# Turning unit genes and the second layer norm by transposing transfers, with the normalized tile and the inverse moved to ScalarE

## The diff under test

- ghat and gh2 are turned by `dma_start_transpose` from SyncE's queue, straight from SBUF into R1; TensorE's transposes of both and ScalarE's copies of both go. The second layer norm is stored as it is (xnd), and each block of 512 tokens is turned on the way back into SBUF, so TensorE's transposes and ScalarE's copies of that tile go too.
- The normalized tile is written by ScalarE (Identity with scale and bias) in place of VectorE, which now only makes the bias. The inverse is an Ln and an Exp on ScalarE in place of a scale and a reciprocal on VectorE.
- At the start ScalarE waits only for its constants, and TensorE for the identity; the gene bias is spread over the partitions by a matmul instead of a broadcast load; the output bias is loaded at tile 6; GpSimd's queue issues Wv and Wo after Wg has landed.
- In attention the load of xr is issued ahead of the store of x2.

```diff
 def sync_program(sp):
     sp.dma_start(out=xa[0][:], in_=xin[0:128, :]).then_inc(s_x[0], 16)
+    sp.dma_start(out=con_sb[:], in_=constsI[:]).then_inc(s_con, 16)
+    sp.dma_start(out=ident_sb[:], in_=identb[:]).then_inc(s_id, 16)
+    sp.dma_start(out=bgB[0:1, :], in_=bgo[0:1, :]).then_inc(s_bg, 16)
+    sp.dma_start(out=onesf_sb[:], in_=onesf[:]).then_inc(s_bg, 16)
+    sp.dma_start(out=xa[1][:], in_=xin[128:256, :]).then_inc(s_x[1], 16)
     for dst, src in CST:
         sp.dma_start(out=dst[:], in_=src[:]).then_inc(s_cst, 16)
-    sp.dma_start(out=xa[1][:], in_=xin[128:256, :]).then_inc(s_x[1], 16)
-    sp.dma_start(out=bgB[:], in_=bass.AP(bgo, 0, [[0, 128], [1, D]])).then_inc(s_bg, 16)
-    sp.dma_start(out=cvec[:], in_=bass.AP(bgo, D, [[0, 128], [1, D]])).then_inc(s_bo, 16)
-    for t in range(2, NT):
-        sp.wait_ge(s_xn, t - 1)
-        sp.dma_start(out=xa[t % 2][:], in_=xin[128 * t:128 * (t + 1), :]
-                     ).then_inc(s_x[t % 2], 16)
+    for t in range(NT + 2):
+        if t + 2 < NT:
+            sp.wait_ge(s_xn, t + 1)
+            sp.dma_start(out=xa[t % 2][:], in_=xin[128 * (t + 2):128 * (t + 3), :]
+                         ).then_inc(s_x[t % 2], 16)
+        if t == 6:
+            sp.dma_start(out=cvec[:], in_=bass.AP(bgo, D, [[0, 128], [1, D]])
+                         ).then_inc(s_bo, 16)
+        if 1 <= t <= NT:
+            q = t - 1
+            sp.wait_ge(s_gh, q + 1)
+            sp.dma_start_transpose(out=turned(q, False), in_=ghat[q % 3][:]
+                                   ).then_inc(s_tg[q % 3], 16)
+        if t >= 2:
+            q = t - 2
+            sp.wait_ge(s_g2, q + 1)
+            sp.dma_start_transpose(out=turned(q, True), in_=gh2[q % 2][:]
+                                   ).then_inc(s_tg2[q % 2], 16)
...
-        sp.dma_start(out=xT2[b % 2][:].rearrange("p (t k) -> p t k", t=4),
-                     in_=xtd[4 * b:4 * b + 4, :, :].rearrange("t p k -> p t k")
-                     ).then_inc(s_xT2[b % 2], 16)
+        sp.dma_start_transpose(out=xT2[b % 2][:].rearrange("p (c q) -> p c q", c=NC),
+                               in_=xnd[512 * b:512 * b + 512, :]
+                               ).then_inc(s_xT2[b % 2], 16)
...
 def gpsimd_program(gp):
     for nh in range(2):
         load_cols(wg_sb, wgT, nh, s_wg[nh])
+    gp.wait_ge(s_wg[1], 16)
     for nh in range(2):
         load_cols(wv_sb, wvT, nh, s_wv[nh])
...
 def tensor_program(te):
-    te.wait_ge(s_cst, N_CST)
+    te.wait_ge(s_id, 16)
     turn_x(0)
+    te.wait_ge(s_bg, 32)
+    for nh in range(2):
+        mm = te.matmul(bank(4 + nh), onesf_sb[0:1, :], bgB[0:1, 512 * nh:512 * nh + 512],
+                       start=True, stop=True)
+    mm.then_inc(s_bm, 1)
...
-                turn(psT[1], ghat[q % 3]).then_inc(s_trh, 1)
...
-                turn(psT[1], gh2[q % 2]).then_inc(s_trh, 1)
...
+            if p == 0:
+                for t in range(qa, qa + 2):
+                    wait_turned(te, t, False)
+                    wait_turned(te, t, True)
...
-            tt = at_step(d, 9)
-            if tt is not None:
-                te.wait_ge(s_x2n, tt + 1)
-                te.wait_ge(s_x2, min(2 * NT, 2 * tt + 4))
-                turn(psT[1], x2n).then_inc(s_t2, 1)
...
 def vector_program(ve):
-    def normed(t):
+    def shift(t):
+        m = mv[:, 2 * (t % 4):2 * (t % 4) + 1]
         ve.wait_ge(s_rs, t + 1)
-        if t >= 2:
-            ve.wait_ge(s_trx, t - 1)
-        ve.tensor_scalar(xn[t % 2][:], xa[t % 2][:], mv[:, 2 * (t % 4):2 * (t % 4) + 1],
-                         rstd[:, t % 4:t % 4 + 1], ALU.subtract, ALU.mult).then_inc(s_xn, 1)
+        ve.scalar_tensor_tensor(m, m, -1.0, rstd[:, t % 4:t % 4 + 1], ALU.mult, ALU.mult
+                                ).then_inc(s_nm, 1)
...
-                ve.tensor_scalar(den1[:], gene[:], 1.0 / (2 * T), 1.0, ALU.mult, ALU.add
-                                 ).then_inc(s_de, 1)
-                ve.wait_ge(s_de, q + 1)
-                ve.reciprocal(inv_sb[:, H * q:H * (q + 1)], den1[:]).then_inc(s_inv, 1)
...
                 if t >= 3:
                     ve.wait_ge(s_W, 2 * (t - 1))
                     ve.wait_ge(s_g2, t - 2)
+                    wait_turned(ve, t - 3, False)
...
 def scalar_program(sc):
-    sc.wait_ge(s_cst, N_CST)
+    sc.wait_ge(s_con, 16)
...
+    def normed(t):
+        sc.wait_ge(s_nm, t + 1)
+        if t >= 2:
+            sc.wait_ge(s_trx, t - 1)
+        sc.activation(xn[t % 2][:], xa[t % 2][:], AF.Identity,
+                      bias=mv[:, 2 * (t % 4):2 * (t % 4) + 1], scale=rstd[:, t % 4:t % 4 + 1]
+                      ).then_inc(s_xn, 1)
...
-                out_h("g", t - 1)
+                sc.activation(ln, gene[:, 16 * (q % 2):16 * (q % 2) + 16], AF.Ln, bias=1.0
+                              ).then_inc(s_li, 1)
+                sc.wait_ge(s_li, q + 1)
+                sc.activation(inv_sb[:, H * q:H * (q + 1)], ln, AF.Exp, scale=-1.0
+                              ).then_inc(s_inv, 1)
...
-                out_h("g2", t - 2)
+            if t + 2 < NT:
+                normed(t + 2)
```

More of the change, by code:

```diff
@@ L93, in build_core @@
     lnq = at("lnq", o + 512, 16, F32)
-    gene = at("gene", o + 576, 16, F32)
-    den1 = at("den1", o + 640, 16, F32)
+    gene = at("gene", o + 576, 32, F32)
     isum = at("isum", o + 704, 16, F32)
@@ L104, in build_core @@
     w64_sb = at("w64_sb", 4864, 128, BF16)
-    o = 5120
+    bandm = at("bandm", 5120, 256, BF16)
+    lni = at("lni", 5632, 32, F32)
+    o = 5760
     bvrep = at("bvrep", o, 1024, BF16)
@@ L154, in build_core @@
     rec = at("rec", w + 2 * KB, 512, F32)
-    x2n = at("x2n", w + 4 * KB, 1024, BF16)
-    xt2 = [at(f"xt2{i}", w + 6 * KB * i, 1024, BF16) for i in range(2)]
+    x2n = [at(f"x2n{i}", w + 4 * KB + 2 * KB * i, 1024, BF16) for i in range(2)]
     ob = [at(f"ob{i}", w + 2 * KB * i, 512, F32) for i in range(3)]
@@ L164, in build_core @@
     esb = contextlib.ExitStack()
-    psT = [esb.enter_context(nc.psum_tensor(f"psT{i}", [128, 1024], BF16)) for i in range(2)]
+    psT = esb.enter_context(nc.psum_tensor("psT", [128, 1024], BF16))
     esb.close()
@@ L174, in build_core @@
     YB = [4, 0]
-    s_cst, s_bg, s_bo = sem("cst"), sem("bg"), sem("bo")
+    s_con, s_cst, s_bg, s_bo = sem("con"), sem("cst"), sem("bg"), sem("bo")
+    s_bm, s_bb = sem("bm"), sem("bb")
     s_wg = [sem("wg0"), sem("wg1")]
@@ L185, in build_core @@
     s_G, s_g, s_sq, s_ssq = sem("G"), sem("g"), sem("sq"), sem("ssq")
+    s_nm, s_id, s_bs, s_li = sem("nm"), sem("id"), sem("bs"), sem("li")
     s_lq, s_rq, s_gh = sem("lq"), sem("rq"), sem("gh")
-    s_W, s_pw, s_ge, s_de, s_inv = sem("W"), sem("pw"), sem("ge"), sem("de"), sem("inv")
-    s_g2, s_trh, s_hT = sem("g2"), sem("trh"), sem("hT")
+    s_W, s_pw, s_ge, s_inv, s_g2 = sem("W"), sem("pw"), sem("ge"), sem("inv"), sem("g2")
+    s_tg = [sem(f"tg{i}") for i in range(3)]
+    s_tg2 = [sem(f"tg2{i}") for i in range(2)]
     s_V, s_vev, s_bvr = sem("V"), sem("vev"), sem("bvr")
@@ L256, in shares, with wait_turned @@
         return ap[:, :, 128:512] if u < 8 else ap
[L259 to L270, removed]
+    def wait_turned(engine, t, second):
+        if second:
+            engine.wait_ge(s_tg2[t % 2], 16 * (t // 2 + 1))
+        else:
+            engine.wait_ge(s_tg[t % 3], 16 * (t // 3 + 1))
+    NB = 2 * (NT - 1) + 8 + 1
     def o_chunk(d):
@@ L324, in sync_program, with store_x2n @@
         sp.wait_ge(s_inv, NT)
-        sp.wait_ge(s_trh, len(HT))
+        for t in range(NT - 3, NT):
+            wait_turned(sp, t, False)
+        for t in range(NT - 2, NT):
+            wait_turned(sp, t, True)
         load_xr(0)
         load_xr(1)
+        def store_x2n(tt):
+            sp.wait_ge(s_x2n, tt + 1)
+            sp.dma_start(out=xnd[128 * tt:128 * (tt + 1), :], in_=x2n[tt % 2][:]
+                         ).then_inc(s_xst[tt % 2], 16)
         for tt in range(NT):
             sp.wait_ge(s_x2, 2 * tt + 2)
+            if tt + 2 < NT:
+                load_xr(tt + 2)
             sp.dma_start(out=x2d[128 * tt:128 * (tt + 1), :], in_=x2[tt % 2][:]
                          ).then_inc(s_x2st[tt % 2], 16)
-            if tt + 2 < NT:
-                load_xr(tt + 2)
             if tt >= 1:
-                sp.wait_ge(s_xt2, tt)
-                sp.dma_start(out=xtd[tt - 1, :, :], in_=xt2[(tt - 1) % 2][:]
-                             ).then_inc(s_xst[(tt - 1) % 2], 16)
+                store_x2n(tt - 1)
             if tt == 6:
                 load_xT2(0)
-        sp.wait_ge(s_xt2, NT)
-        sp.dma_start(out=xtd[NT - 1, :, :], in_=xt2[(NT - 1) % 2][:]
-                     ).then_inc(s_xst[(NT - 1) % 2], 16)
+        store_x2n(NT - 1)
         load_xT2(1)
@@ L419, in turn_x @@
                 te.wait_ge(s_xT, t)
-            turn(psT[0], xn[t % 2]).then_inc(s_trx, 1)
+            for c in range(NC):
+                mm = te.transpose(psT[:, 128 * c:128 * c + 128],
```

(93 more changed lines are left out.)

23 lines of the change are left out of this document (7 added, 16 removed).

## The program it belongs to

```
x = x + attn(layernorm(x))                    # layer 0
x = x + ffn(layernorm(x))

attn:  g = x @ Wg.T + bg;  v = x @ Wv.T + bv          # 16 heads of 64
       corr = (g . g^T) / (|g||g|^T + 1e-8), masked to j <= i, j >= i - 128
       corr = (corr + 1) / 2
       denom = mean_j(corr) + 0.5
       fitness = 1 / (denom * sum_i(1 / denom))
       out = softmax(corr * fitness, masked) @ v;  out @ Wo.T + bo
ffn:   h = relu(x @ W_fc.T)^2;  y = h @ W_proj.T
       out = (spikes of y over 5 leaky steps) / 5
```

## Where the time went without the edit

| what | value |
|---|---|
| median of three runs | 820.61 us (818.62 to 822.11) |
| the profiled execution's own time; its span | 819.11 us; 818.0 us (slowest core; cores 804.1 to 818.0) |
| busy: PE, PEld, DVE, ACT, POOL | 738.5, 358.0, 483.9, 282.4, 43.0 us |
| first ScalarE instruction / first gene matmul / its second half | 17.46 / 25.09 / 31.25 us |
| gene stage, one tile (69.20 to 78.40 us): PE, DVE, ACT busy | 9.20, 8.55, 5.55 of 9.20 us |
| DMA share 0 to 12, 12 to 24, 24 to 35 us | 0.83, 1.06, 1.10 |
| DMA share 60 to 120, 120 to 180 us | 0.20, 0.09 |
| DMA share 260 to 330, 330 to 400 us | 0.84, 0.81 |
| share of the span in the chain that ended last | PE 77%, DMA 9%, DVE 6%, issue 4%, ACT 3% |

### Profiler output for the unedited kernel

The page is one execution under the profiler, slowest core; times in us unless marked ns, Lnnn a source line. Parts: engine busy times, 40 slices in busy tenths (PEclk is TensorE's granted clock), DMA queues, the critical chain, the costliest instruction groups (busy, mean ns, idle before and its releaser), DMA issues.

```text
span 818.0 us, 13181 instructions; the slowest of 8 cores (804.1 to 818.0 us)
## 1 busy us (share of the span) xinstructions
PE 738.5 (90%) x4544; PEld 358.0 (44%) x4544; DVE 483.9 (59%) x761; ACT 282.4 (35%) x449; POOL 43.0 (5%) x37
## 2 busy tenths in 40 slices
PE   0569999988899596998999999999999999999996
PEld 0235555543455253544444444444444444444442
DVE  0399999973698485765434664326563256643357
ACT  0246556645678484843420013300033200233000
POOL 2011121121000000000000000000000000000000
PEclk9989999999899797999999999999999999999998
DMA  9992111002969679794911220012210011200021
GB/s 167 201 168 74 54 52 52 28 0 66 156 181 192 196 165 255 171 277 97 261 53 30 74 81 23 1 52 65 91 52 0 1 52 65 91 0 1 14 91 52
DMA packets 30112, 75.71 MB, mean 93 GB/s; under 512 B 2912, under 2 KB 7136, under 8 KB 29024
## 3 DMA queue, kind: packets, MB, share of 16 engines
q1 hardware_dynamic: 19536, 51.80, 19.3%
q0 software_dynamic: 10512, 23.07, 18.3%
HBM read 76.96 MB, written 20.97 MB: 120 GB/s over the span
## 4 chain that ended last, share of the span: by engine, by line
PE 77%; DMA 9%; DVE 6%; issue 4%; ACT 3%; DVEq 0%; POOL 0%; SPq 0%; ACTq 0%; POOLq 0%
PE ps L552 27%; PE ps L576 25%; PE ps L429 7%; PE ps L444 6%; DMA xr<-xin 5%; DMA wg_sb<-wgT 3%; PE ps L601 3%; PE psT L412 3%; ACT e L893 2%; DVE cnt L808 1%; PE ps L526 1%; DVE x L748 1%; DVE pvT L759 1%; PE ps L456 1%; PE ps L459 1%
## 5 line engine op out<-in xcount | busy, mean ns | idle before, releaser
L899 ACT ACTIVATE frb<-ps 128x512 f32<-128x512 f32 x128 | 76.4, 597 | 312.7 <-PE ps L552 297.6
L733 DVE TENSOR_TENSOR hA<-frb 128x512 bf16<-128x512 f32 x96 | 64.8, 690 | 78.7 <-ACT frb L899 78.7
L808 DVE SCALAR_TENSOR_TENSOR cnt<-ps,cnt 128x512 bf16<-128x512 f32 x128 | 88.5, 692 | 16.1 <-DVE cnt L803 5.7
L576 PE MATMUL ps<-wpB,hA 128*128 128x512 bf16 x384 | 85.7, 379 | 0.0
L803 DVE TENSOR_SCALAR cnt<-ps 128x512 bf16<-128x512 f32 x32 | 22.0, 687 | 94.3 <-PE ps L576 94.3
L444 PE MATMUL ps<-wg_sb,xnT 128*128 128x512 bf16 x256 | 62.4, 399 | 6.1 <-ACT xnT L848 3.2
L552 PE MATMUL ps<-xT2a,wfcA 128*128 128x512 bf16 x256 | 65.7, 379 | 0.0
L552 PE MATMUL ps<-xT2a,wfcB 128*128 128x512 bf16 x256 | 65.7, 379 | 0.0
L552 PE MATMUL ps<-xT2b,wfcB 128*128 128x512 bf16 x256 | 65.7, 379 | 0.0
L552 PE MATMUL ps<-xT2b,wfcA 128*128 128x512 bf16 x256 | 65.7, 379 | 0.0
L601 PE MATMUL ps<-wo_sb,pvT 128*128 128x512 bf16 x256 | 65.6, 403 | 0.0
(11 more groups left out here) (96 smaller groups left out, 990.5 us busy)
## 6 DMA issues: line engine op xcount, KB each, us to landing
xa<-xin SPq DMA_DIRECT2D x16, 512.0 KB, 3.6
xr<-xin SPq DMA_DIRECT2D x16, 512.0 KB, 7.1
x2d<-x SPq DMA_DIRECT2D x16, 512.0 KB, 6.6
x2r<-x2d SPq DMA_DIRECT2D x16, 512.0 KB, 4.5
out<-ob SPq DMA_DIRECT2D x32, 256.0 KB, 2.0
wfcA<-wfcT POOLq DMA_DIRECT2D x4, 1024.0 KB, 22.9
xtd<-xt SPq DMA_DIRECT2D x16, 256.0 KB, 7.0
wfcB<-wfcT POOLq DMA_DIRECT2D x4, 1024.0 KB, 16.3
```

What stands on the lines that cost most here:

```text
L576: mm = te.matmul(bank(y0 + nh), hid(f)[:, 128 * tti:128 * tti + 128], wproj(f, nh), start=(f == 0), stop=(f == NF - 1))
L733: ve.tensor_tensor(hid(f), frb[F % 3][:], frb[F % 3][:], ALU.mult).then_inc(s_h, 1)
L808: op = ve.scalar_tensor_tensor(cnt[(n + k) % 2][:], y, TH[k], cnt[(n + k - 1) % 2][:], ALU.is_gt, ALU.add)
L899: sc.activation(frb[F % 3][:], bank(FB[F % 4]), AF.Relu).then_inc(s_r, 1)
```

## On the chip

New time over old: 1.0183, so slower.

The changed kernel takes 840.68 us (median of four runs, 832.39 to 925.53) against 820.44 us for the kernel before. Some executions of either kernel are several per cent longer than the rest, and the comparison that leaves them out gives a ratio of 1.0183, 95% interval 1.0126 to 1.0239: about 15 us, or 1.8%, slower. The profiled execution took 834.91 us with a span of 833.8 us on core 3.

What follows compares the result with a forecast made beforehand. The prediction took TensorE to set the gene stage's pace, with full transfer engines at the start and xr waits in attention. Savings of 6, 11 and 7 us summed to 24 us, so 797 us, range 782 to 840 us.

Steps and rivals of the forecast that it cites:

- 6 us at the start: Start, wait for Wg until 31.25 us: taking about 1 MB of broadcasts out of the way saves 6 us.
- 11 us in the gene stage: Gene stage, paced by TensorE at 9.20 us a tile: falling to 8.3 us over some 13 tiles saves 11 us.
- 7 us in attention: Attention: 0.55 us of TensorE and a 1.02 us ScalarE copy go per tile; with waits for xr remaining, 7 us off.
- The step that failed: Gene stage: VectorE, busy 8.55 us a tile, loses about 1.2 us and so stays just under the new 8.3 us pace.
- 8.3 us of the forecast: Gene stage: time per tile, from 9.20 us, once two turned tiles of 0.45 us each leave TensorE.
- The half of this point that concerned xr: Attention: issuing xr ahead of the store of x2 moves the wait of about 20 us rather than ending it.
- The rival: Gene stage: transposing transfers at 4.0 us each make a tile 11.6 us, kernel about 843 us; chance of slower 0.32.

## Afterwards

### Why the prediction was wrong

The forecast was 797 us, 782 to 840, out of three savings: 6 us at the start, 11 us in the gene stage, 7 us in attention. Measured were 840.68 us and a ratio of 1.0183, slower.

**The main cause: the gene stage got longer, not shorter.** On the slowest core the first score product starts 16.3 us later (207.6 against 191.3 us), and the span grew by 15.8 us. Of the 16.3 us, 3.5 us lie before the first product with Wv and 12.8 us between it and the first scores. Cores at full clock lost about 5 us in that second stretch, to a longer round through VectorE and ScalarE (9.50 us a tile against 9.20 us); the slowest core lost about 7 us more, at a lower clock.

With the normalized tile back on VectorE and the load of Wo held back, the first scores start at 180.5 to 184.1 us on all eight cores, 8 to 10 us earlier than in the kernel before; single late cores then spread the time from 808.32 to 827.67 us, median 823.64 us. With the first transposing block load cut in four as well, the median is 804.59 us, 1.7% faster than the kernel before. So the work taken off TensorE can be turned into time, once what came with it is undone: the longer round, the full transfer engines at the start and the long block load.

**The step that failed.** "VectorE, busy 8.55 us before, loses the normalized tile and the inverse (about 1.2 us), so it stays just under." The work did go: VectorE was busy about 7.5 us a tile after the change. But the round did not become shorter, it grew from 9.20 to 9.50 us. A share of busy time was read as room, and the operation taken off VectorE was counted as gone from the round. VectorE had no room: its 8.55 us of 9.20 leave out pauses of 0.1 us between operations that wait for each other, and in a round of the kernel before the only wait of VectorE with a named reason is 0.20 us, for TensorE. When the gene transfers alone were put into the kernel before, so that TensorE was relieved and VectorE was not, TensorE became free for 9 us in 80 and a round still took 9.27 us.

**Moving the normalized tile to ScalarE lengthened the loop.** It takes 0.81 us on VectorE and 1.24 us on ScalarE, behind a bias step of 0.15 us and two hand-overs, and TensorE's banded product, on which VectorE waits next, stands behind the turning of that tile. Counting the work taken off VectorE missed that it stays in the round. Measured: 9.50 us a tile at full clock after the change, 8.75 us with the tile back on VectorE and all else as changed. Even those 8.75 us are above the 8.3 us of the forecast; that the step down from 9.27 us is the inverse, moved to ScalarE, is likely but no run has that part alone.

**A lower clock on some cores.** On the slowest core and its neighbour the granted clock was 0.81 through the gene stage, and with TensorE busy without a gap a tile took 9.98 us. From the first product with Wv to the first scores these cores took 140.4 and 141.5 us, the other six 133.4 to 134.8, the kernel before 128.7 to 130.4. The prediction had no such term; the kernel before was granted 1.00 there on all cores of its profiled execution. The gene transfers alone, put into the kernel before, brought such a pair of cores in three of four executions, which took 833.18 to 834.97 us; the fourth took 825.35 us.

**The start gave back what it won.** "I count 6 us off": the second half of the first gene product did start 5.2 us earlier (26.00 against 31.25 us). The prediction put this to the broadcasts alone; Wv and Wo were taken out of Wg's way too, and no run separates the two, so that the size came out is in part luck. But the load of the fifth tile then took 21.2 us to land, and two transposing transfers held SyncE's queue for 6.5 and 6.7 us instead of 1.2, because Wv and Wo, now issued behind Wg, kept the transfer engines full (DMA share 1.07 to 1.21 in the stretches between 28 and 66 us on the slowest core). The first product with Wv began 3.5 us later on the slowest core; with only the load of Wo held back it began at 59.0 to 61.8 us instead of 65.1 to 67.9.

**Attention: 7 us forecast, none measured.** From the first scores to the second matrix the median core took 226.2 us, 227.1 before. With the normalized tile on VectorE and Wo held back, undoing the second layer norm made this stretch 5.8 us longer in the median core, so the saving exists; but the first transposing block load, issued among the weights, held SyncE's queue, and with it the loads of xr and the stores of x2, for 27 to 33 us on the changed kernel's cores (4.06 us for the third block, of the same size, on the slowest core). That the one used up the other is argued from the rows, not shown by a run: cut in four, the load left this stretch at a median of 224.2 us. The half of this point that concerned xr was right: issued ahead of the store of x2, it only moved the wait of 22 us to that store.

**The rival named the time but not the reason, which is luck.** 843 us were given for transposing transfers at 4.0 us each that pace the gene stage. They hold the queue for 1.2 us and land in 2.9 us, and no tile waited for them once the weights were in. They cost time in another way: among the weights at the start, and by the lower clock that came with them.

What remains open: why some pairs of cores are granted 0.81. In the profiled executions it came only where TensorE had stood idle without a break for 5 to 12 us before the stage (the changed kernel, the same with the normalized tile back on VectorE, the kernel before with the gene transfers), but 16 of 24 cores there ran at 1.00. With Wo held back that idle stretch was at most 4.1 us, and all cores of those profiled executions ran at 0.99 to 1.00; but an execution without a trace, with Wo alone held back, has a pair of cores at a mean clock of 0.92 and 0.93 (0.95 to 0.97 on the others). No run isolates it.

### What to carry to other kernels

Before counting on a relieved engine, take one round of the loop from the timeline and follow what waits for what: an engine whose gaps are all pauses between operations that wait for each other has no room, whatever its busy share says, and an operation moved to another engine stays in the round, with two hand-overs more. Issue long transposing transfers in pieces, or where the transfer engines are free, and never in the same queue ahead of a load that the next step waits for; the time of the issue on the queue, not only the landing, shows it. With eight cores the slowest counts: compare the stages core by core, since a gain on seven cores is not seen in the time when one is late.

### What the runs showed of the hardware

- **The issue of a transposing transfer takes longer when the transfer engines are full.** 256 KB: 1.22 us on SyncE's queue in free time, 6.5 us among the weights; 1 MB: 4 to 7 us in free time, 26 to 54 us among the weights, where a plain load of the same block left the queue after 0.37 to 0.64 us. The Trainium skill, page "Perfetto Trace Analysis", section "DMA Instruction — HWDGE (DVE, Sync)", says that the profiled bar of such an instruction covers the generating of its descriptors, and that the engines start on them before that ends when there are more than the buffer holds. The rows fit this: 36 transposing transfers brought some 50,000 packets under 512 B, and the bar grew with the load on the engines. That a full buffer is what holds the queue, no run here shows.
- **A transposing transfer of 256 KB took some 40% longer to land than a plain one:** 2.9 us from SBUF to SBUF against 2.0 to 2.1 us from SBUF to DRAM. "TRN2 transpose DMAs are as fast as regular DMAs", says the Trainium skill on the page "Advanced Engine Details and Errata", section "X-Bar Transpose (TRN2)"; that does not quite hold for these rows, which have different destinations too, and it leaves out how long the issue holds the queue.
- **A granted clock of 0.81, steady for over 100 us, on pairs of cores.** After the change cores 2 and 3 had it from about 75 us to about 200 us with TensorE busy throughout, while cores 0 and 1 of the same die had 1.00; with the gene transfers alone it was cores 6 and 7, with 1.00 on cores 4 and 5. The Trainium skill, page "TensorE: Matmul & The Clock Gate", section "Seeing it yourself", tells of a peak-current limiter that takes a whole die to 13/16 of the full clock; 13/16 is 0.8125, which agrees with the number; that the whole die goes there does not agree with these rows.
